# A Mamba-2 block beside a routed expert layer: a second PSUM bank for the output projection, and another order of taps, skip and projection in the loop over chunks

**Trace summary.** The page is one execution under the profiler, slowest core; times in us unless marked ns, Lnnn a source line. Parts: engine busy times, 40 slices in busy tenths (PEclk is TensorE's granted clock), DMA queues, the critical chain, the costliest instruction groups (busy, mean ns, idle before and its releaser), DMA issues. The chain is left out here.

```text
span 748.1 us, 15187 instructions
## 1 busy us (share of the span) xinstructions
PE 617.5 (83%) x3702; PEld 523.4 (70%) x3703; DVE 578.0 (77%) x1455; ACT 470.9 (63%) x1016; POOL 426.1 (57%) x622
## 2 busy tenths in 40 slices
PE   1885649989999999999999988679999999999700
PEld 1885227777778777787777777668888888888600
DVE  7867998978898888988889898766676666666254
ACT  1343457678778887787877887446666666666400
POOL 4541007666777667766776757705666666666700
PEclk9999999989999999998999999969999999999955
DMA  9970100000000000000000003333333333332179
GB/s 303 275 168 0 31 1 23 24 24 25 28 27 23 23 23 28 25 19 23 27 23 27 23 23 112 114 86 109 105 110 108 105 105 106 107 106 83 40 303 371
DMA packets 64653, 61.50 MB, mean 82 GB/s; under 512 B 9242, under 2 KB 55710, under 8 KB 64624
## 3 DMA queue, kind: packets, MB, share of 16 engines
q1 hardware_dynamic: 56176, 44.11, 20.4%
q0 software_dynamic: 8448, 17.06, 6.7%
HBM read 30.19 MB, written 31.47 MB: 82 GB/s over the span
## 5 line engine op out<-in xcount | busy, mean ns | idle before, releaser
L491 POOL DMA_INDIRECT moe_d<-raw,slot_st x136 | 133.7, 983 | 93.9 <-issue 71.4
L464 POOL DMA_INDIRECT slots_d<-rows,slot_st x128 | 136.6, 1067 | 74.1 <-POOL rows L459 52.8
L1134 DVE SCALAR_TENSOR_TENSOR act<-raw,taps,act 128x512 f32<-128x512 f32 x192 | 146.3, 769 | 14.7 <-ACT act L564 13.8
L703 ACT ACTIVATE l_sb<-bank 128x256 f32<-128x256 f32 x136 | 44.8, 381 | 73.8 <-PE bank L931 73.8
L440 POOL TENSOR_TENSOR xde<-xb,e_end 128x256 f32<-128x256 f32 x64 | 47.3, 740 | 69.8 <-DVE xb L1207 68.6
L1322 DVE CAST x_hi<-bank 128x256 fp32r<-128x256 f32 x68 | 28.8, 424 | 65.1 <-PE bank L940 65.0
L829 PE MATMUL bank<-xb,m_sb 128*128 128x64 f32 x512 | 72.2, 287 | 6.7 <-POOL xde L440 4.6
L829 PEld LDWEIGHTS bank<-xb,m_sb 128*128 128x128 f32 x512 | 67.5, 202 | 8.5 <-issue 4.8
L959 PE MATMUL bank<-act,raw 128*128 x544 | 72.0, 275 | 0.0
L959 PEld LDWEIGHTS bank<-act,raw 128*128 128x128 f32 x544 | 66.1, 192 | 0.2 <-issue 0.2
L931 PE MATMUL bank<-xw_hi,x_hi 128*128 x136 | 60.4, 444 | 5.4 <-DVE m_sb L1333 5.4
(11 more groups left out here) (233 smaller groups left out, 1710.4 us busy)
## 6 DMA issues: line engine op xcount, KB each, us to landing
slots_d<-rows SPq DMA_DIRECT2D x8, 1122.0 KB, 13.0
rows<-slots_d SPq DMA_DIRECT2D x68, 132.0 KB, 2.2
x_sb<-in_x SPq DMA_DIRECT2D x8, 512.0 KB, 6.2
act<-in_x SPq DMA_DIRECT2D x64, 64.0 KB
xw_hi<-moe_d SPq DMA_DIRECT2D x8, 512.0 KB, 9.6
xw_lo<-moe_d SPq DMA_DIRECT2D x8, 512.0 KB, 10.5
out<-x_sb SPq DMA_DIRECT2D x8, 512.0 KB, 13.2
moe_d<-raw,slot_st POOLq DMA_INDIRECT x136, 2.3
```

The costliest lines, as they stand in the source:

```text
L464: nc.gpsimd.indirect_dma_start(out=slots_d, out_offset=bass.IndirectOffsetOnAxis(ap=slot_st[:, r, c:c + 1], axis=0), in_=rows[:, r, c, :], ...
L491: nc.gpsimd.indirect_dma_start(out=moe_d, out_offset=bass.IndirectOffsetOnAxis(ap=slot_st[:, r, c:c + 1], axis=0), in_=ym[r % R][:, c * D: ...
L703: a = A(l_sb[:, r % 2, c * F:(c + 1) * F], bank[2 + 2 * (r % 2) + c][:, 0:F], ACT.Silu)
L1134: V.scalar_tensor_tensor(out=group_act(par)[:, t, :], in0=proj[:, t, k:k + GT], scalar=taps[:, t, k:k + 1], in1=group_act(par)[:, t, :], o ...
```

**Old kernel.**

| | before |
|---|---|
| time, median of three runs | 749.27 us (745.81 to 754.74) |
| profiled execution, its own time | 749.84 us |
| its span | 748.1 us |
| PE busy | 617.5 us (83%) |
| DVE busy | 578.0 us (77%) |
| ACT busy | 470.9 us (63%) |
| POOL busy | 426.1 us (57%) |
| the taps, L1134, on DVE | x192, mean 769 ns |
| stretch 270 to 310 us (40 us), in the loop | PE busy 38.11, DVE 33.17, ACT 32.27; granted clock 0.91 |
| stretch 310 to 350 us, in the loop | PE busy 36.85, DVE 33.26, ACT 31.34; granted clock 0.87 |
| stretch 350 to 390 us, in the loop | PE busy 37.53, DVE 36.86, ACT 31.67; granted clock 1.00 |

**Task.**

```python
def _mamba2_layer(x, ln_w, ln_b, W_in, conv_w, conv_b, dt_bias, A_log, D, rms_w, W_out):
    ...
    zxbcdt = xn @ W_in.T                          # z 256, xBC 512, dt 4 columns
    ...
    xp = jnp.pad(xBC, ((0, 0), (D_CONV - 1, 0), (0, 0)))
    conv = conv_b + sum((xp[:, k:k + l, :] * conv_w[:, k] for k in range(D_CONV)))
    xBC = conv * jax.nn.sigmoid(conv)
    ...
    Y_diag = jnp.einsum('bcln,bcsn,bhcls,bcshp->bclhp', Cc, Bc, Lmat, Xc)
    ...
    Y_off = jnp.einsum('bcln,bchpn,bhcl->bclhp', Cc, states_prev, state_decay_out)
    Y = (Y_diag + Y_off).reshape(b, l, NHEADS, HEADDIM)
    Y = Y + xs * D[None, None, :, None]           # skip
    y = y * (z * jax.nn.sigmoid(z))               # gate
    y = y * jax.lax.rsqrt(jnp.mean(y * y, -1, keepdims=True) + EPS) * rms_w
    out = y @ W_out.T
    return x + out
```

**Modification.** The projection's result goes to bank 7 or bank 1 by the parity of the chunk, and so `project_out` waits for the `keep_out` of two chunks ahead and not of one. Bank 1 held the turned y; that goes to the second half of bank 6, whose first half `middle` writes. So `middle` now waits for the skip of two chunks before, and `outputs` for the `turn_y` behind it. ScalarE's `keep_out` ahead of the silu of a group moves behind it. In the first chunk of a group TensorE does `project_out` behind `middle` and `turn_y`. On VectorE the skip that stood in the first chunk of a group moves to the chunk ahead, between the two products of `by_token` (X dt and M), and the taps are dealt three to a chunk (before: 2, 3, 4, 3), in the third chunk two of them behind M.

```diff
+        out_ps = (bank[7], bank[1])
+        yt_ps = bank[6][:, DI:2 * DI]
...
-            def keep_out(nn):
+            def keep_out(nn, u):
                 act_e.wait_ge(norm_done, 4)
                 act_e.wait_ge(o_done, nn + 1)
                 act_e.wait_ge(xn_done, nn + 1)
-                A(x_sb[:, tile_ix(nn), :].rearrange("p a d -> p (a d)"), bank[7][:, 0:D], ACT.Copy)
-                A(ssq[:, tile_ix(nn)], bank[7][:, D:D + 1], ACT.Copy).then_inc(o_kept, 1)
+                A(x_sb[:, tile_ix(nn), :].rearrange("p a d -> p (a d)"), out_ps[u][:, 0:D], ACT.Copy)
+                A(ssq[:, tile_ix(nn)], out_ps[u][:, D:D + 1], ACT.Copy).then_inc(o_kept, 1)
...
                     if not (first and j < 2):
                         square(nn - 2, j % 2)
+                    if q == 3 and not (first and j < 4):
+                        keep_out(nn - 4, j % 2)
...
                             decays(nn + 2, j % 2)
-                        if not (first and j < 4):
-                            keep_out(nn - 3)
                         if more:
                             silu(nxt, 1 - g)
...
                 # middle
                     pe.wait_ge(y_done, nn)
+                    if not (is_first(b) and j < 2):
+                        pe.wait_ge(skip_done, nn - 1)
...
                 # turn_y
-                    tp = nc.tensor.transpose(bank[1][:, c * P:(c + 1) * P], y_sb[:, u, c * P:(c + 1) * P], ident[:, :])
+                    tp = nc.tensor.transpose(yt_ps[:, c * P:(c + 1) * P], y_sb[:, u, c * P:(c + 1) * P], ident[:, :])
...
                 # project_out
-                    pe.wait_ge(o_kept, nn)
+                    pe.wait_ge(o_kept, nn - 1)
...
-                    if not (first and j < 3):
-                        project_out(nn - 3, (j - 3) % 2, first and j < 4)
+                    if q and not (first and j < 3):
+                        project_out(nn - 3, (j - 3) % 2, first and j < 5)
...
                     middle(b, j)
                     if not (first and j < 1):
-                        turn_y(nn - 1, (j - 1) % 2, first and j < 2)
+                        turn_y(nn - 1, (j - 1) % 2)
+                    if not q and not (first and j < 3):
+                        project_out(nn - 3, (j - 3) % 2, first and j < 5)
...
                 # outputs
                 dve.wait_ge(mid_done, nn + 1)
+                if not (is_first(b) and j < 1):
+                    dve.wait_ge(yt_done, nn)
...
                 # gate
                 dve.wait_ge(skip_done, nn + 1)
+                if not isinstance(nn, int) or nn > 1:
+                    dve.wait_ge(o_done, nn - 1)
...
-            FILL = (((0, 0), (0, 0), (0, 0), (3, 5)),
-                    ((5, 6), (0, 0), (6, 7), (7, 8)),
-                    ((8, 10), (10, 11), (11, 12), (0, 0)),
+            FILL = (((0, 0), (0, 0), (0, 0), (3, 6)),
+                    ((0, 0), (0, 0), (6, 8), (8, 9)),
+                    ((0, 0), (0, 0), (9, 10), (10, 12)),
                     ((0, 0), (0, 1), (1, 2), (2, 3)))
...
-                    if not (first and j < 2):
+                    if q and not (first and j < 2):
                         skip(nn - 2, (j - 2) % SC)
...
-                    if not (last and j == SC - 1):
+                    if q < 3:
                         by_token(b, j + 1, lambda: fill(2))
+                    elif not (last and j == SC - 1):
+                        by_token(b, j + 1, lambda: skip(nn - 1, j - 1))
+                        fill(2)
                     fill(3)
```

More of the change, by code:

```diff
@@ L640, in sequence @@
                     if q < 3 and not (first and j < 4):
-                        keep_out(nn - 4)
+                        keep_out(nn - 4, j % 2)
                     if q < 3:
@@ L690, in _ @@
             weights_high(3)
-            keep_out(NT - 4)
-            keep_out(NT - 3)
+            keep_out(NT - 4, 0)
+            keep_out(NT - 3, 1)
             for n_ in (NT - 2, NT - 1):
@@ L695, in _ @@
             for n_ in (NT - 2, NT - 1):
-                keep_out(n_)
+                keep_out(n_, n_ % 2)
             act_e.wait_ge(ms_done, 1)
@@ L833, in middle, with turn_y @@
                 mm(bank[6][:, 0:DI], b_sb[:, u, :], xde[:, u, :], start=True, stop=True).then_inc(mid_done, 1)
-            def turn_y(nn, u, early):
+            def turn_y(nn, u):
                 pe.wait_ge(y_done, nn + 1)
-                if not early:
+                if not isinstance(nn, int) or nn > 0:
                     pe.wait_ge(skip_done, nn)
                 for c in range(2):
-                    tp = nc.tensor.transpose(bank[1][:, c * P:(c + 1) * P], y_sb[:, u, c * P:(c + 1) * P], ident[:, :])
+                    tp = nc.tensor.transpose(yt_ps[:, c * P:(c + 1) * P], y_sb[:, u, c * P:(c + 1) * P], ident[:, :])
                 tp.then_inc(yt_done, 1)
@@ L845, in project_out @@
                 if not early:
-                    pe.wait_ge(o_kept, nn)
+                    pe.wait_ge(o_kept, nn - 1)
                 for c in range(2):
-                    mm(bank[7][:, 0:D], yg[:, u, c * P:(c + 1) * P], wo_sb[:, c, :], start=(c == 0), stop=(c == 1))
+                    mm(out_ps[u][:, 0:D], yg[:, u, c * P:(c + 1) * P], wo_sb[:, c, :], start=(c == 0), stop=(c == 1))
                 for c in range(2):
-                    m = mm(bank[7][:, D:D + 1], sq[:, u, c * P:(c + 1) * P], ones[:, 0:1], start=(c == 0),
+                    m = mm(out_ps[u][:, D:D + 1], sq[:, u, c * P:(c + 1) * P], ones[:, 0:1], start=(c == 0),
                            stop=(c == 1))
@@ L898, in _ @@
             project_out(NT - 3, (NT - 3) % 2, False)
-            turn_y(NT - 1, (NT - 1) % 2, False)
+            turn_y(NT - 1, (NT - 1) % 2)
             project_out(NT - 2, (NT - 2) % 2, False)
@@ L1247, in skip @@
                     sk = V.scalar_tensor_tensor(out=yd_sb[:, c * P:(c + 1) * P], in0=ab[:, XT0 + c, cs],
-                                                scalar=ds_c[:, c:c + 1], in1=bank[1][:, c * P:(c + 1) * P],
+                                                scalar=ds_c[:, c:c + 1], in1=yt_ps[:, c * P:(c + 1) * P],
                                                 op0=ALU.mult, op1=ALU.add)
```

**Outcome.** Slower: a run takes 0.64% more time than it did.

The changed kernel takes 754.87 us (median of 26 runs, 753.51 to 763.43); the kernel before, run beside it, 751.52 us (26 runs, 745.35 to 756.38). The ratio is 1.0064, with a 95% interval of 1.0039 to 1.0089: slower by 0.6%, and above the range forecast. The two medians alone lie 3.35 us, 0.4%, apart.

The account below looks back on a forecast made before the run. VectorE was taken to bound the loop, nearly gapless except for waiting once a group for the last chunk's middle. Savings of 0.6 plus 0.1, less 0.3, gave 0.4 us a group, 6 us over 16 groups: 743 us, between 732 and 752.

Parts of the forecast that it names:

- The sum: Per group of four chunks: 0.6 plus 0.1, less 0.3, is 0.4 us saved, 6 us over 16 groups, to 743 us.
- The tap that leaves the third chunk gains nothing: On VectorE: the tap goes to the first chunk, where VectorE has no idle time to fill, so no gain.
- The middle starts at most 0.1 us sooner than before: Last chunk of a group: the middle must now wait for VectorE's skip, so it starts at most 0.1 us sooner.
- outputs' wait for turn_y costs 0.3 us: Behind the middle in a group's last chunk: outputs also waits for turn_y, estimated to cost 0.3 us a group.
- A shorter idle time on TensorE should save most of the clock's 0.6 us: Ahead of the last chunk's middle: idle TensorE slows its clock, losing 0.6 us a group; less idling saves most of it.
- The other way that the prediction named: Waits on skip and turn_y leave TensorE as idle, clock falls as often, 0.3 us a group: 754 us; no separate chance.
- twelve groups: VectorE's 19.5 us of waiting for the last chunk's middle was spread over twelve groups, 1.6 us each.
- 40%: Share of group borders said to lose 1.4 us to the slow clock, giving 0.6 us a group.

**Why the prediction was wrong.**

The prediction was 743 us, from 732 to 752, and the kernel takes 754.87 us, slower than before by a ratio of 1.0064.

**The main cause.** The waits that the shared bank needs cost 14.8 us, and the new dealing of the taps gives back only 10.9 us of it. With the new dealing alone the kernel before falls from 750.83 to 739.94 us. With the middle's wait for the skip added it takes 747.96 us, and with outputs' wait for turn_y added as well 754.77 us. Nothing else of the change is in that last kernel, and it has the changed kernel's time (754.87 us). These differences of medians cross two chips, on which the kernel before took 750.83 and 749.83 us; by the ratios to it the waits cost 2.3% and the dealing gives 1.6%, about 17 and 12 us. The prices hold for the new dealing. The changed kernel with all of VectorE's order put back, dealing and skip, took 758.95 us, 8 us above the kernel before, and with only the dealing put back 757.60 us, so that beside the waits the dealing gives at most 3 us and not 11.

The totals show this, but the traces spread it otherwise than the totals suggest. A group of four chunks ends at a border, where VectorE waits for the middle of the last chunk. Between the second and the fifteenth border, 13 groups, one group lasted 23.45 us before, 23.09 with the new dealing alone, 23.17 with the skip wait, 23.45 with both waits, and 23.78 in the changed kernel. So there the two waits only use up what the dealing gives, and the last 0.33 us come from the rest of the change: the taps fill 9.34 us a group against 8.81 with the two waits. Outside of these groups the changed kernel is 2.5 us quicker than the one with both waits. Each of these figures is from one profiled execution. The two waits come from putting turned y into the bank that the middle writes. The Trainium skill, PSUM — Partial Sum Buffer, section "PSUM bank collisions raise a hardware error", says that two engines may not be at one bank and the same partitions at once, whichever columns they touch. No run here shows such a collision.

**The sum.** The prediction had 0.4 us a group less: 0.6 from the clock, 0.1 from an earlier middle, 0.3 lost to turn_y. The measured group got 0.33 us longer, 0.7 us off. Half of that lies at the border, where 0.37 us came from the clock, nothing from the middle, and 0.26 went to turn_y. The other half, 0.35 us, is VectorE's own list away from the border, which the prediction took as unchanged.

**The tap that leaves the third chunk gains nothing.** This was the step that failed worst. It took the new dealing as a tap moved from one chunk to another, and did not look at what VectorE's gate releases. With the new dealing alone the time fell by 1.6%. The gate of the third chunk releases ScalarE's square, and ScalarE then works straight on to keep_out, which ends 3.4 us behind the gate's start with either dealing. Two taps that stood ahead of the gate now stand behind it, so that outputs starts 3.5 us behind the gate's start instead of 2.7. So keep_out is over before outputs starts, project_out runs ahead of y, and the middle starts 0.06 us behind y's end. In the kernel before it started 0.61 us behind y's end at 12 of 13 borders, held by project_out. VectorE's idle time at the border fell from 1.72 to 0.80 us a group. That the taps ahead of the gate are the ones that matter is read from the traces; they were not moved by themselves in any run. Missing this gain alone would have made the forecast too high. It came out too low because the same early project_out uncovered the price of the skip wait, told next.

**The middle starts at most 0.1 us sooner than before.** That is right as a comparison with the kernel before: it starts 0.62 us behind y's end now and 0.61 before. What the prediction missed is that the wait for project_out was no longer there to hide the skip's 0.52 us, once the taps were dealt anew. The new wait for the skip took over at the very moment when it began to cost. With it the kernel with the new dealing went from 739.94 to 747.96 us, 8 us that the prediction put at nothing. In the two traces VectorE stood 0.53 us longer at a border, but a group grew by 0.08 us only, as the taps and the gate got shorter. Of the 4.9 us between the two traces 4.2 stand ahead of the second border, where TensorE stood 2.00 us, its granted clock fell to 0.51 and the middle's first eight matmuls took 1.94 us against 1.10. That is one trace of each kernel.

**outputs' wait for turn_y costs 0.3 us.** The mechanism and the size at one full-clock border hold: outputs starts 2.41 us behind the middle's start instead of 2.15. In the time it cost 6.8 us, from 747.96 to 754.77 us with this wait added, 0.4 us a group; in the traces a group grew by 0.28 us.

**A shorter idle time on TensorE should save most of the clock's 0.6 us.** The idle time ahead of the middle did not get shorter: 1.27 us before, 1.33 now, because the wait for ScalarE became a wait for the skip. The clock's loss fell all the same, less than forecast. The middle at the border takes 2.23 us on average against 2.60, it ran longer than at full clock (2.00 us) by over 0.4 us at 4 of 13 borders against 7 of 13, and the granted clock between 200 and 440 us went from 0.95 to 0.98. So 0.37 us a group was saved and not 0.6, and of it 0.26 went to turn_y. The other way that the prediction named, TensorE as idle as before, the clock falling just as often and 754 us, has nearly the measured time and the idle time right, but the clock fell less often.

**A size that was off.** The prediction took 240 us of the loop for twelve groups. A group lasts 23.45 us, so it was ten, and the idle time at the border is 1.7 to 1.9 us a group. The prediction's 0.6 us lost to the clock has the right size by luck: the middle's mean length before, 2.60 us, is 0.60 above the 2.00 at full clock. But from the prediction's own figures, a mean wait of 1.6 us, a wait of 2.60 us where the clock is slow and 1.4 us lost in that, the slow borders are 29% and not 40%, and the loss is 0.4 us a group.

**A term that was missing.** The taps' own time was taken as fixed. A tap went from 769 to 802 ns in the mean, and the taps fill 0.9 us a group more of VectorE's list, partly made good by a gate and by other idle time that got 0.3 us shorter each. By itself it is not the cause: with the old dealing put back into the changed kernel the taps fell to 8.81 us a group, and the time was 757.60 us.

What stays open: the second bank, the later keep_out, the moved skip and the moved project_out together seem worth nothing (754.87 against 754.77 us), but that is a loss of 4.3 us in 13 groups and a gain of 2.5 us outside them in the traces, and they were not tried one by one. A second bank for the projection with turned y in a bank of its own was not tried either: in this kernel the change needed the bank of turned y.

**What to carry to other kernels.**

Before giving a buffer a second bank, count the waits that its old neighbours inherit, and look which of them lies on the loop from one state to the next: here the wait that went, TensorE's for keep_out, 16.7 us in 240, had held the middle, but the inherited wait for the skip ends at the same point to 0.1 us, and the other inherited one, for turn_y, came on top. Moving filler work behind the operation that another engine waits for, here two taps behind the gate, can be worth more than the buffer, so try the reordering by itself first. When two waits end almost together, taking one away is worth nothing unless the other moves too, and an added wait that looks free can begin to cost as soon as something else gets faster.

**What the runs showed of the hardware.**

A tap that follows the one on whose result it builds, with no other work between, starts 0.78 us after it and leaves 0.035 us of idle time. With two channel tiles in turn in the same places one pair came to 0.66 us and another to 0.71 us without idle time, and the whole kernel from 754.87 to 752.46 us.

The third tap in the first chunk of a group took 1.24 us on average over 12 groups of the changed kernel; before, the same tap stood in the second chunk and took 0.90. The timeline of after (start, us, engine, line) shows what runs beside it:

```profile
330.67 2.80 DVE L1141 SCALAR_TENSOR_TENSOR act<-raw,taps,act 128x512 f32<-128x512 f32 x3
...
332.27 0.62 POOL L443 TENSOR_TENSOR xde<-xb,e_end 128x256 f32<-128x256 f32 x1
332.83 0.69 POOL L452 COPY rows<-meta 128x4 f32 x1
```

GpSimd's multiply starts while the last of the three taps runs, and its small copy, which takes 0.19 us in other chunks, takes 0.69. The Trainium skill, SBUF — State Buffer, section "Who interferes with whom", says that a VectorE instruction with two SBUF inputs contends with a GpSimd instruction that reads SBUF. The traces agree that instructions get longer when the two engines meet: the tap, and the small copy. GpSimd's multiply took 0.62 us here, as in most chunks, and which of them held the port cannot be read from the traces. In the kernel with the new dealing and the skip wait the tap took 0.75 us in every second of 12 groups, where neither the multiply nor the copy ran beside it, and 1.26 to 1.32 in the others, where both did. No run took the GpSimd work away, so this cause is argued from the overlap and not shown by an experiment.
